# All score products on VectorE, the softmax ahead of v, and the layer norm at the head of its group

**Profiler page.** The page is one execution under the profiler, slowest core; times in us unless marked ns, Lnnn a source line. Parts: engine busy times, 40 slices in busy tenths (PEclk is TensorE's granted clock), DMA queues, the critical chain, the costliest instruction groups (busy, mean ns, idle before and its releaser), DMA issues.

```text
span 7116.9 us, 59057 instructions; the slowest of 8 cores (7083.0 to 7116.9 us)
## 1 busy us (share of the span) xinstructions
PE 5236.6 (74%) x22880; PEld 2232.5 (31%) x22880; DVE 1534.0 (22%) x1787; ACT 1213.9 (17%) x2053; POOL 921.9 (13%) x934
## 2 busy tenths in 40 slices
PE   5444654547344554543799999999999999999992
PEld 2112210122012210122344444444444444444441
DVE  2112311141112321142311111111111111111112
ACT  2112120122012120112211111111111111111111
POOL 1330023201330023201000000000000000000000
PEclk8557775768557775676899999999999999999996
DMA  4103420215103320225032131231322313223113
GB/s 78 24 12 59 77 47 15 49 31 100 24 12 59 64 55 12 47 42 110 12 48 45 27 48 28 44 48 24 48 33 39 48 24 48 38 34 48 24 24 115
DMA packets 138928, 314.45 MB, mean 44 GB/s; under 512 B 13474, under 2 KB 50594, under 8 KB 126370
## 3 DMA queue, kind: packets, MB, share of 16 engines
q0 software_dynamic: 121520, 268.50, 23.3%
q1 hardware_dynamic: 17138, 42.18, 1.8%
HBM read 566.50 MB, written 12.58 MB: 81 GB/s over the span
## 4 chain that ended last, share of the span: by engine, by line
PE 68%; DVE 9%; DMA 8%; POOL 6%; ACT 4%; issue 4%; DVEq 0%; SPq 0%; ACTq 0%; POOLq 0%
PE PD L825 25%; PE PD L794 25%; PE PD L297 8%; PE PD L438 7%; POOL prod L423 6%; DVE AB L541 3%; DMA wpan<-wq_p 3%; DVE prod L423 3%; PE PD L604 3%; DMA wor<-wo_h 2%; ACT vt_st L463 1%; DMA s_stg<-s_scr 1%; DMA wpan<-wk_p 1%; PE PD L278 1%; PE PB L472 1%
## 5 line engine op out<-in xcount | busy, mean ns | idle before, releaser
L794 PE MATMUL PD<-AB 128*128 128x512 bf16 x8192 | 1790.7, 379 | 0.6 <-ACT AB L801 0.6
L836 DVE SCALAR_TENSOR_TENSOR AFr<-PD,gate,AFr 128x1024 f32<-128x1024 f32 x512 | 657.2, 1284 | 2861.3 <-PE PD L825 2861.3
L801 ACT ACTIVATE AB<-PD 128x512 bf16<-128x512 f32 x1024 | 611.2, 597 | 2911.0 <-PE PD L794 2910.9
L794 PEld LDWEIGHTS PD<-AB 128*128 128x128 bf16 x8192 | 803.0, 98 | 967.1 <-issue 3.2
L438 PE MATMUL PD<-prod,sel_s 128*16 128x512 bf16 x1024 | 478.6, 591 | 700.1 <-POOL prod L423 462.2
L297 PE MATMUL PD<-xnT_f,wpan 128*128 128x512 bf16 x3072 | 761.1, 400 | 284.2 <-DMA wpan<-wq_p 199.5
L825 PE MATMUL PD<-wpan,AB 128*128 128x512 bf16 x4096 | 894.6, 379 | 1.5 <-DVE AFr L836 1.5
L423 POOL TENSOR_TENSOR prod<-AB 128x1024 bf16<-128x1024 bf16 x256 | 549.7, 2147 | 1078.0 <-PE PD L438 759.4
L825 PEld LDWEIGHTS PD<-wpan,AB 128*128 128x128 bf16 x4096 | 400.1, 98 | 485.6 <-issue 1.9
L423 DVE TENSOR_TENSOR prod<-AB 128x1024 bf16<-128x1024 bf16 x256 | 232.5, 908 | 1364.2 <-PE PD L438 899.4
L297 PEld LDWEIGHTS PD<-xnT_f,wpan 128*128 128x128 bf16 x3072 | 294.0, 102 | 701.5 <-issue 446.9
(11 more groups left out here) (80 smaller groups left out, 1807.7 us busy)
## 6 DMA issues: line engine op xcount, KB each, us to landing
AB<-w1t POOLq DMA_DIRECT2D x256, 256.0 KB, 17.7
wpan<-wk_p POOLq DMA_DIRECT2D x32, 1024.0 KB, 8.5
wpan<-wq_p POOLq DMA_DIRECT2D x32, 1024.0 KB, 10.1
wpan<-wv_p POOLq DMA_DIRECT2D x32, 1024.0 KB, 8.0
wor<-wo_h POOLq DMA_DIRECT2D x64, 512.0 KB, 6.0
wpan<-w2t POOLq DMA_DIRECT2D x128, 256.0 KB, 8.8
x_st<-xr SPq DMA_DIRECT2D x32, 512.0 KB, 4.1
xnT_f<-w2t POOLq DMA_DIRECT2D x64, 256.0 KB, 6.1
```

Of the source, the lines that this page charges most:

```text
L794: last = S.emit("pe", lambda e, lhs=lhs, dc=dc, pp=pp, g=g: e.matmul(PD[0][:, pp * 512:pp * 512 + 512], lhs, xnT_ffn[:, dc * 2048 + g * 51 ...
L801: e_sil = S.emit("act", lambda e, fc=fc, pp=pp: e.activation(hT[:, fc * 512:fc * 512 + 512], PD[0][:, pp * 512:pp * 512 + 512], AF.Silu), ...
L836: e.scalar_tensor_tensor(acc[:, t16 * 1024:t16 * 1024 + 1024], PD[bi][:], gate[:, t16 * 8 + ex:t16 * 8 + ex + 1], acc[:, t16 * 1024:t16 * ...
```

**Timings so far.**

| what | us |
|---|---|
| time, median of 2 runs | 7883.64 (7875.15 to 7892.13) |
| profiled execution, its own time | 7118.52 |
| profiled execution, span of the slowest core (core 2) | 7116.9 |
| TensorE matmul busy in that span | 5236.6 (74%) |
| VectorE busy | 1534.0 (22%) |
| ScalarE busy | 1213.9 (17%) |
| GpSimd busy | 921.9 (13%) |

**Reference program.**

```python
xn = _layernorm(x)
# attention over the heads of each token
q = (xn @ Wq + bq).reshape(b, s, h, d)      # k and v likewise
c, sn = (jnp.cos(phase), jnp.sin(phase))
qr, qi = (q * c, q * sn)
kr, ki = (k * c, k * sn)
scores = (einsum('bshd,bsgd->bshg', qr, kr) + einsum('bshd,bsgd->bshg', qi, ki)) * scale
attn = softmax(scores, axis=-1)
out = einsum('bshg,bsgd->bshd', attn, v)
s = jnp.swapaxes(out, 1, 2).reshape(b, s, h * d) @ Wo + bo
# experts
h = silu(einsum('btd,efd->btef', xn, W1))
y = einsum('btef,edf->bted', h, W2)
g = silu(einsum('bte,bted->btd', gate, y))  # gate: two of eight, normalized
x = x + s * g
```

**Patch.** Three things change. The imaginary products move from GpSimd to VectorE, still in buffer 1 (the list prod_sl names the same two buffers). The softmax block moves, unaltered, from behind the v projection to ahead of it. The layer norm and transposes of a group (emit_front_ln) are emitted at the head of that group rather than behind the v projection of the group before it. The moved softmax block is shown only at its new place.

```diff
@@ -316,7 +316,8 @@
             xn_bf.append(AFr[:, 10240:11264])
 
             pan_ring = Ring(2)
-            prod_ev = {0: None, 1: None}
+            prod_sl = [prod[0][:], prod[1][:]]
+            prod_ev = {i: None for i in range(2)}
             wo_ring = Ring(2)
             prod_ring = Ring(2)
             x_ring = Ring(2)
@@ -345,9 +346,8 @@
                     last = e_tr
                 return last
 
-            e_xnT_next = emit_front_ln(0)
             for g in range(NG):
-                e_xnT = e_xnT_next
+                e_xnT = emit_front_ln(g)
                 _stop(f"g{g}_ln")
 
                 k_ev_last = []
@@ -415,13 +415,13 @@
                         for ri in range(2):
                             srcq = qrT if ri == 0 else qiT
                             srck = krT if ri == 0 else kiT
-                            peng = "dve" if ri == 0 else "pool"
-                            prslot = ri
+                            peng = "dve"
                             for cp in range(4):
+                                prslot = ri
                                 prrel = prod_ev[prslot]
                                 e_pr = S.emit(peng, lambda e, prslot=prslot, cp=cp, gg=gg,
                                               srcq=srcq, srck=srck: e.tensor_mul(
-                                    prod[prslot][:],
+                                    prod_sl[prslot],
                                     srcq[:, cp * 1024:cp * 1024 + 1024],
                                     srck[:, (gg * 8 + 2 * cp) * 512:(gg * 8 + 2 * cp) * 512 + 1024]),
                                     after=[q_ev_byc[2 * cp], q_ev_byc[2 * cp + 1],
@@ -438,7 +438,7 @@
                                                    sp_=is_last: e.matmul(
                                         PD[1][0:16, 0:512],
                                         sel_s[:, pair * 16:pair * 16 + 16],
-                                        prod[prslot][:, half * 512:half * 512 + 512],
+                                        prod_sl[prslot][:, half * 512:half * 512 + 512],
                                         start=st, stop=sp_),
                                         after=aftm, ms=(half == 1))
                                     sc_state["first"] = False
@@ -446,6 +446,44 @@
                                 sc_state["last"] = e_smm
 
                 _stop(f"g{g}_q")
+                e_sc = S.emit("dve", lambda e: e.tensor_scalar_mul(sco[:], PD[1][0:16, 0:512],
+                                                                   consts[0:16, 5:6]),
+                              after=[sc_state["last"], e_c], ms=True)
+                sc_state["first"] = True
+                sc_state["aft0"] = e_sc
+                atn_evs = []
+                for tt in range(NT):
+                    key = ("PD1T",)
+                    aft = [e_sc] + bank_guard(key)
+                    e_t = S.emit("pe", lambda e, tt=tt: e.transpose(
+                        PD[1][:, 512 + tt * 16:512 + tt * 16 + 16],
+                        sco[:, tt * 128:tt * 128 + 128], eyef[0:16, 0:16]), after=aft, ms=True)
+                    e_a = S.emit("dve", lambda e, tt=tt: e.tensor_copy(
+                        atn[:, tt * 16:tt * 16 + 16], PD[1][:, 512 + tt * 16:512 + tt * 16 + 16]),
+                        after=[e_t], ms=True)
+                    bank_ev[key] = [e_a]
+                    atn_evs.append(e_a)
+                smax_evs = []
+                for tt in range(NT):
+                    for h in range(H):
+                        c0 = tt * 16 + h * 4
+                        e_m = S.emit("dve", lambda e, c0=c0, tt=tt, h=h: e.reduce_max(
+                            smx[:, tt * 4 + h:tt * 4 + h + 1], atn[:, c0:c0 + 4], AX.X, negate=True),
+                            after=[atn_evs[tt]], ms=True)
+                        e_e = S.emit("act", lambda e, c0=c0, tt=tt, h=h: e.activation(
+                            atn[:, c0:c0 + 4], atn[:, c0:c0 + 4], AF.Exp,
+                            bias=smx[:, tt * 4 + h:tt * 4 + h + 1],
+                            accum_out=zs[:, tt * 4 + h:tt * 4 + h + 1]), after=[e_m], ms=True)
+                        smax_evs.append(e_e)
+                e_zr = S.emit("dve", lambda e: e.reciprocal(zr[:], zs[:]), after=smax_evs, ms=True)
+                e_attn = None
+                for tt in range(NT):
+                    for h in range(H):
+                        c0 = tt * 16 + h * 4
+                        e_attn = S.emit("dve", lambda e, c0=c0, tt=tt, h=h: e.tensor_scalar_mul(
+                            atn[:, c0:c0 + 4], atn[:, c0:c0 + 4],
+                            zr[:, tt * 4 + h:tt * 4 + h + 1]), after=[e_zr], ms=True)
+
                 _stop(f"g{g}_smax")
                 v_last = None
                 for pan in range(8):
@@ -483,46 +521,6 @@
                         bank_ev[keyt] = [e_vt]
                         v_last = e_vt
                     pan_ring.release(pslot, lastmm)
-
-                if g + 1 < NG:
-                    e_xnT_next = emit_front_ln(g + 1)
-                e_sc = S.emit("dve", lambda e: e.tensor_scalar_mul(sco[:], PD[1][0:16, 0:512],
-                                                                   consts[0:16, 5:6]),
-                              after=[sc_state["last"], e_c], ms=True)
-                sc_state["first"] = True
...
-                            zr[:, tt * 4 + h:tt * 4 + h + 1]), after=[e_zr], ms=True)
 
                 _stop(f"g{g}_v")
                 out_ev_tiles = []
```

More of the change, by code:

```diff
@@ L485, in build_program @@
                     pan_ring.release(pslot, lastmm)
-                if g + 1 < NG:
-                    e_xnT_next = emit_front_ln(g + 1)
-                e_sc = S.emit("dve", lambda e: e.tensor_scalar_mul(sco[:], PD[1][0:16, 0:512],
-                                                                   consts[0:16, 5:6]),
-                              after=[sc_state["last"], e_c], ms=True)
-                sc_state["first"] = True
-                sc_state["aft0"] = e_sc
-                atn_evs = []
```

**Forecast.** Bound: the score stage's serial chain of products and matmuls, plus TensorE's waits for panels loaded behind GpSimd products. 358 + 195 + 25 = 578 us off 7883.64 gives 7306, rounded to 7300 us, between 7170 and 7430.

**Effect.** Run time went down by 7.1%.

| what | before | after |
|---|---|---|
| median of the timed runs, us | 7878.93 (10 runs) | 7209.74 (11 runs) |
| profiled execution, its own time, us | 7118.52 | 6601.50 |
| span of the slowest core in it, us | 7116.9 (core 2) | 6600.0 (core 7) |

The kernel became faster: the ratio of its time to that of the kernel before is 0.9288, with a 95% interval of 0.9243 to 0.9333. The profiled executions differ by 7118.52 - 6601.50 = 517 us.

The account below looks back on a forecast made before the run.

Parts of the forecast that it names:

- The shorter product step: Score stage: a pair of heads falls from 19.0 us to near 13.4, 5.6 us for each of 64 pairs, about 358 us.
- The panel waits: Before q projections of three heads and at the v stage: TensorE's waits go, about 49 us a group, 195 us in all.
- The softmax: Between layer norm and weighted sum: 12.4 us open; moved ahead of v, part runs under two projections, 6 us a group, 25 us.
- The layer norm: Next group's norm only moves from behind v to behind the output projection and stays just as open: nothing gained.
- The rival that would have taken the gain back: Experts' stage loses all the gain by clock, norm between matmul stages adds cold starts: 7850 us; 0.04 for within 2%.

**Why the prediction came near, and what it mis-sized.**

**The main cause was named.** Moving all products to VectorE made the kernel faster, in two ways at once: the product steps became shorter, and the panel loads no longer stood behind products in GpSimd's stream. With that one line changed and all else as before, the kernel took 0.9262 of the time before (0.9235 to 0.9289), where the full change took 0.9288. TensorE's waits for products fell from 700.1 to 363.8 us, and its waits for q and v panels from 228.0 to 35.8 us.

**The shorter product step held.** It was worked out that a pair of heads would fall from 19.0 to 13.4 us, as six steps of 1.95 us and two overlapped ones; the trace has 13.45. With the loads held back, so that the steps alone were shorter, the kernel took 0.9528 of the time before. Yet the term, 5.6 us for each of 64 pairs or 358 us, was too large: the waits fell by 336. The steady pair was taken for all pairs, and the first pair of a head gained less, for the reason that the next paragraph gives; for one head TensorE's waits for products fell from 43.7 to 22.7 us, 21.0 rather than 22.4.

**Not all of a pair's gain is GpSimd's own slowness.** The kernel before has these two rows in one pair (timeline of the score stage):

```profile
378.09 2.12 POOL L423 TENSOR_TENSOR prod<-AB 128x1024 bf16<-128x1024 bf16 x1 [1.30 <-PE PD L438]
378.91 1.85 DVE L423 TENSOR_TENSOR prod<-AB 128x1024 bf16<-128x1024 bf16 x1 [11.27 <-PE PD L438]
```

VectorE's product takes 0.69 us alone and 1.85 when it starts during GpSimd's, ending 0.55 us after it. On the chain of a pair stand three GpSimd products of 2.12 us and one such slowed VectorE product, so of the 5.55 us about 3 x (2.12 - 0.69) = 4.3 are the slower engine and 1.85 - 0.69 = 1.2 the collision. In the first pair of a head VectorE's first product was done during the projection, and the other three took 0.69 us each: no collision. That gives 4.3 + 3 x 5.55 = 21.0 us a head, as measured. This split is worked out from one trace; no run here removed the collision alone. The prediction took the period from the rows and so had both without naming the second. The Trainium skill, page "SBUF — State Buffer", section "Who interferes with whom", states that a VectorE instruction with two SBUF inputs contends with a GpSimd instruction that reads SBUF; this trace agrees, with 1.85 us against 0.69.

**The panel waits were the order of GpSimd's stream.** The loads of the next q panels and of the first v panel stood in GpSimd's stream behind its products, so they were asked for late; the gain from that was forecast as 195 us, and the waits fell by 192. With the loads put ahead of the products and the products left on GpSimd, the q waits fell from 199.5 to 35.7 us; with the loads held back in the changed kernel they returned to 193.0.

**The softmax was about right.** Its move ahead of the v projection was taken as 6 us a group, 25 us, since part of it would run under two projections. Before, 12.4 us of it stood open between the layer norm and the weighted sum. Now the first v eviction waits for it until 416.19 - 407.95 = 8.2 us after its start, and only one projection, of 3.57 us, runs meanwhile. With products and softmax moved, attention ended 33 us earlier than with the products alone, on the four cores that can be compared; the ratios of these two kernels, 0.9216 and 0.9262, differ by 0.0046, some 30 us, though their intervals overlap. So the size was a little more than forecast, with one projection above it rather than two.

**The layer norm was wrong.** Its move from behind v to the head of its group was said to leave it just as open, at no cost. Its arithmetic does stand open for nearly as long at either place: 25.8 us from the last v eviction to the weighted sum with the norm put back behind v (521.16 to 546.98 us), 29 us from its first row to the first k projection in the changed kernel (700.43 to 729.44 us). What the step left out is the loads and the overlap. In the new place its x loads stand behind the spills in SyncE's order, so the norm's first row waits 4.63 us for x, and the k projection can't start under the last spills any more: it starts 35 us after the last evictions began, where it started 4.3 us before them with the norm behind v. With only the norm put back, attention ended 23 to 42 us earlier on every core, 30.5 us on average, so the term put at nothing was a loss of about 31 us. TensorE's wait for the norm rose from 62.6 to 104.3 us by the whole change; its wait for the weighted sum fell from 261.5 to 236.1, but that is the softmax's doing: with the softmax moved and the norm left behind v it was 227.4 us.

**Sum.** 578 us were forecast and the profiled executions differ by 517. By the terms as measured, 336 for the product waits, 192 for the panel waits and 33 for the softmax, less 31 for the norm, make 530. The products were taken 22 us too high, the panels 3, and the norm's 31 us were not in the sum; the softmax was taken 8 us too low. No row here places the last 13 us; the ends of attention on two cores of one execution differ by up to 20 us in the changed kernel and 33 us in the kernel before.

**What of it was luck.** That 7300 us lies near the measured median says little. It was subtracted from 7883.64 us, which is 765 us above the profiled execution for a reason that the prediction left open, and single executions ran from 7122.64 to 7936.91 us before and from 6604.23 to 7433.92 after, so a median depends on which of them it holds. The fair comparison is the ratio: 7300 / 7883.64 = 0.926 was forecast and 0.9288 measured.

**The rival that would have taken the gain back did not happen.** Its first half was that the experts' stage would lose by a lower clock what attention gained: the experts took 3867.8 us before and 3861.6 after on the same core, at a granted clock of 0.96 both times. Its second half was that the norm between two matmul stages would slow the matmuls behind it: a projection matmul took 397 ns on average after, against 400 before, so nothing of the kind shows.

**What to carry to other kernels.**

An engine whose stream holds both arithmetic and the loads of the next stage delays those loads by all its arithmetic, even if its busy share is low: here GpSimd was busy 13% of the span, and its order cost 192 us. Where a product and its consumer alternate through one buffer, the time is the sum of their durations and the waits between them (0.69 + 1.26 us a step here), so moving work to an engine that is three times as fast pays although that engine then does all of it alone. When a block moves in program order, look at each queue it uses, also that of its loads: the norm's arithmetic stood open for nearly as long as before (29 against 25.8 us), but its loads fell behind the spills, and the move cost 10 us a group.

**What the runs showed of the hardware that wasn't expected.**

A VectorE product of two bf16 operands of 128x1024 took 0.69 us alone, 1.85 us when it started during a GpSimd product of the same size, and 3.05 us when it started during a GpSimd load issue that was followed by such a product (251.51 us in the run with the loads ahead). When VectorE's started 0.04 us before GpSimd's (352.21 and 352.25 us, kernel before), it kept 0.69 us and GpSimd's took 2.63 rather than 2.12. With all products on VectorE the 512 of them took 683 to 694 ns each, though the panel loads were still issued by GpSimd meanwhile; one ran from 355.60 us during an issue from 355.51 to 356.04 us, and took 0.69. By these rows, the issue of a load alone didn't slow them.
